# A cross-attention and channel-mix layer rewritten: plain fp32 products, scores by key, and new orders on all engines

## The chip, the cores and the metric

The kernel runs on the 8 NeuronCores of one Trainium2 chip. Each core takes 4 of the 32 batches and works alone; no data passes between cores. The metric is the device time of the slowest core in microseconds (us), of which the median over runs is given.

## The reference

A core computes for each of its 4 batches, with 256 tokens x, 77 keys y and 256 features:

```python
# cross-attention
xn     = layernorm(x)                      # no gain, eps 1e-5
x_proj = relu(xn @ W.T + b)                # 256 x 256
y_proj = relu(y @ W.T + b)                 # 77 x 256
scores = where(mask, -inf, x_proj @ y_proj.T)
x1     = x + softmax(scores) @ y
# channel mix
z      = layernorm(x1)
z_prev = z shifted by one token, zero in front
xr, xk = mu_r * z + (1 - mu_r) * z_prev, mu_k * z + (1 - mu_k) * z_prev
r      = sigmoid(xr @ W_r.T)
k_act  = square(relu(xk @ W_k.T))
out    = x1 + r * (k_act @ W_v.T)
```

## The kernel before, in words

A program is written for each engine: SP issues loads and stores, GpSimd (POOL), ScalarE (ACT), VectorE (DVE) and TensorE (PE) each run a list of steps in an order written out by hand at the end of its block, and semaphores tie them. P = 128 partitions, NB = 4 batches, TB = 2 tiles of 128 tokens a batch, C = 2 halves of the 256 features, K = 77 keys.

The first norm is not applied to x. `project_x(b)` multiplies the raw x (`xT`, features on partitions) with W into `u_bank[b]`, and `add_mean_bias(b)` adds minus the mean times the row sums of W, and the standard deviation times b, as a product of a few rows (`ms_rows` with `wb_rows`). The factor 1/std, which is positive, then goes through the relu into the scale of the exponential. The rows come about so: `stats1`, `moments1`, `add_eps1` on DVE, `std1_of` (a power) and `parts_ms` (a high and a low part) on POOL, `transpose_ms` on PE, `rows_ms` on ACT or DVE. The sums of the rows of W are made on ACT (`weight_sums`, with `w_nat`, a second copy of W loaded for it), cut in parts on ACT and POOL and turned by PE (`transpose_wb`).

Most products are split: an fp32 operand is cut in a high part of type fp32r and a low one, and a product is three fp32r products (`parts3`: high by high, high by low, low by high). This holds for `project_x`, `project_y`, `channel_r`, `channel_kv`, and `channel_k` of batch 1; the parts are made by `weight_high`, `weight_low`, `inputs_high`, `inputs_low`, `mix_high`, `mix_low`, `square_high`, `value_low` and others on ACT, DVE and POOL. Plain fp32 are `scores`, `attend`, and `channel_k` of batches 0, 2 and 3 (`PLAIN_K`).

`scores(b)` makes, for each tile of 128 tokens, a product of one mask row with ones and two products with 128 tokens as weights and 77 keys streaming, so that the scores of a token lie on one partition; `greatest`, `scale_greatest` (DVE) and `exponentials` (ACT) work on them. Then `transpose_prob`, `copy_probT`, `attend`, `residual1`, the second norm (`stats2`, `moments2`, `add_eps2`, POOL's `spread2`, `norm2`), `transpose_z`, `scale_z` (ACT) and `add_before` (DVE) for the token shift, `channel_k`, `relu_k`, the square, `channel_r`, `tanh_r`, `channel_kv`, `gate`, `residual2`, and the store. x in memory is laid out as 128 partitions x 8 tiles x 256, so that the two tiles of a batch are 2 KB out of every 8 KB.

PE begins with 10 products of zeros (`WARM`). Lines that the rows name: L485, L490 and L496 are the first norm's statistics and variance, L254 a power on POOL, L365 `copy_probT`, L382 `scale_z`, L596 `gate`, L602 `residual2` on DVE; on PE L711 to L713 are the three parts of a split product, L741 `project_x`, L748 `add_mean_bias`, L776 and L778 `scores` (mask, product), L786 `transpose_prob`, L794 `attend`, L825 a plain `channel_k`.

## Time and profile before

| | us |
|---|---|
| median of the runs shown | 67.47 |
| their lowest and highest | 67.16 and 67.88 |
| span of the profiled execution, slowest core | 65.1 |
| spans of its 8 cores | 59.7 to 65.1 |
| busy on the slowest core: PE, DVE, ACT, POOL | 53.1, 42.1, 30.3, 31.3 |

The profile is one execution. Its span goes from the first to the last instruction of a core; the execution's own time is not recorded beside it, so it is set against the runs shown, which include what lies around the span. PE busy is the time in which a product is under way, with ends that overlap; PEld is its load of weights. A row of a stretch has its borders, its length, the busy us (and instructions) of PE, PEld, DVE, ACT and POOL, the granted clock of PE as a share of 2.4 GHz, the busy share of the DMA engines and the GB/s they moved; "bank" is any of PE's eight output banks.

### The profile page before, as it was taken

The page shows a single profiled execution, that of the slowest core. Times are in us where ns is not written, and L with a number is a line of the kernel's source. Part 1 is how long each engine was busy: PE and PEld are TensorE (multiplying, and loading weights), DVE is VectorE, ACT ScalarE, POOL GpSimd, SP SyncE. Part 2 cuts the span into 40 slices and gives each one's busy share as a digit, 9 for nine tenths or more (in the row PEclk, how much of TensorE's full clock was granted, in tenths as well). Part 3 has the DMA queues.
Part 4 walks back from the last instruction along what each step waited for, and adds up shares of the span by engine and source line. Part 5 has one row for each costly group of instructions (what it writes and reads, how often), then busy time and mean ns, then how long its engine had stood idle before and what let it go on. Part 6 is the DMA issues. An engine that isn't in the chain of part 4 may idle for free.

```text
span 65.1 us, 1301 instructions; the slowest of 8 cores (59.7 to 65.1 us)
## 1 busy us (share of the span) xinstructions
PE 53.1 (82%) x303; PEld 43.9 (67%) x304; DVE 42.1 (65%) x121; ACT 30.3 (47%) x76; POOL 31.3 (48%) x51
## 2 busy tenths in 40 slices
PE   0999914999589999998999999997979999994000
PEld 0334904988378899685896789995859899983000
DVE  2320337033888389999849918989695999998400
ACT  0912073346115365036959907965929569600000
POOL 4959248904329887562200770887910525207000
PEclk9999998569999999999655579999999999999955
DMA  0678889899960000000000000000000000044491
GB/s 0 174 244 117 244 227 110 160 351 266 341 237 20 10 0 5 0 0 5 0 0 0 0 0 0 10 0 5 0 0 0 0 0 0 0 161 161 154 152 26
DMA packets 2895, 5.17 MB, mean 80 GB/s; under 512 B 379, under 2 KB 635, under 8 KB 2888
## 3 DMA queue, kind: packets, MB, share of 16 engines
q1 hardware_dynamic: 2824, 5.09, 30.3%
q8 instruction: 3, 0.05, 0.3%
q14 instruction: 4, 0.03, 0.2%
q0 software_dynamic: 64, 0.00, 0.1%
HBM read 4.04 MB, written 1.05 MB: 78 GB/s over the span
## 4 chain that ended last, share of the span: by engine, by line
PE 46%; DMA 17%; DVE 9%; issue 8%; SPq 6%; POOL 4%; DVEq 2%; ACT 1%; POOLq 0%; ACTq 0%
DMA x<-x_tok 17%; PE bank L825 11%; PE bank L778 7%; PE bank L711 5%; PE bank L713 4%; PE bank L712 4%; PE bank L794 4%; PE bank L808 3%; PE bank L741 3%; POOL rstd L254 3%; DVE xn L556 2%; DVE x L535 2%; PE bank L776 1%; DVEq L58 1%; PE bank L786 1%
## 5 line engine op out<-in xcount | busy, mean ns | idle before, releaser
L270 POOL TENSOR_TENSOR mix_r_lo<-mix_r,mix_r_hi 128x512 fp32r<-128x512 f32 x3 | 3.8, 1275 | 10.2 <-ACT mix_r_hi L387 5.4
L485 DVE BATCH_NORM_STATS2 bn<-x 128x6 f32<-128x256 f32 x8 | 3.0, 418 | 7.2 <-DMA x<-x_tok 7.1
L825 PE MATMUL bank<-mix_k,w 128*128 128x256 f32 x24 | 7.2, 464 | 0.1
L825 PEld LDWEIGHTS bank<-mix_k,w 128*128 128x128 f32 x24 | 5.5, 237 | 1.3 <-issue 0.4
L778 PE MATMUL bank<-yp,xp 128*128 128x77 f32 x32 | 6.2, 323 | 0.0
L869 PE MATMUL bank<-zeros 128*128 128x512 bf16 x10 | 4.4, 626 | 1.7 <-POOL zeros L211 1.7
L236 POOL TENSOR_TENSOR mv<-ve,half 128x2 f32<-128x2 f32 x4 | 3.0, 739 | 4.6 <-DVE ve L496 4.6
L778 PEld LDWEIGHTS bank<-yp,xp 128*128 128x128 f32 x32 | 4.9, 218 | 0.4
L382 ACT ACTIVATE mix_k<-bank,cols 128x256 f32<-128x256 f32 x8 | 3.4, 471 | 3.2 <-PE bank L808 3.2
L225 POOL TENSOR_TENSOR xT_lo<-xT,xT_hi 128x512 fp32r<-128x512 f32 x3 | 3.8, 1270 | 2.1 <-DVE ve L496 2.1
L276 POOL TENSOR_TENSOR k_lo<-k_act,k_hi 128x512 fp32r<-128x512 f32 x3 | 3.9, 1297 | 1.9 <-DVE k_act L580 1.9
L711 PE MATMUL bank<-w_hi,mix_r_hi 128*128 128x256 f32 x16 | 4.8, 298 | 0.0
L711 PE MATMUL bank<-w_hi,k_hi 128*128 128x256 f32 x16 | 4.7, 294 | 0.0
L280 POOL TENSOR_TENSOR w_lo<-w,w_hi 128x512 fp32r<-128x512 f32 x3 | 4.2, 1397 | 0.9 <-DVE w_hi L471 0.9
L535 DVE SCALAR_TENSOR_TENSOR x<-bank,inv_sum,x 128x256 f32<-128x256 f32 x8 | 3.5, 472 | 1.7 <-PE bank L794 1.7
L713 PE MATMUL bank<-w_hi,k_lo 128*128 128x256 f32 x16 | 4.5, 281 | 0.0
L712 PE MATMUL bank<-w_lo,k_hi 128*128 128x256 f32 x16 | 4.5, 281 | 0.0
L713 PE MATMUL bank<-w_hi,mix_r_lo 128*128 128x256 f32 x16 | 4.5, 280 | 0.0
L712 PE MATMUL bank<-w_lo,mix_r_hi 128*128 128x256 f32 x16 | 4.5, 280 | 0.0
L556 DVE TENSOR_SCALAR xn<-x,mv,rstd 128x256 f32<-128x256 f32 x6 | 3.9, 679 | 0.8 <-POOL rstd L254 0.7
L254 POOL TENSOR_TENSOR rstd<-ve,neg_half 128x2 f32<-128x2 f32 x4 | 3.1, 784 | 2.6 <-DVE ve L551 2.6
L349 ACT ACTIVATE xp<-bank 128x512 f32<-128x512 f32 x4 | 2.4, 593 | 4.2 <-PE bank L748 4.2
(110 smaller groups left out, 149.5 us busy)
## 6 DMA issues: line engine op xcount, KB each, us to landing
w<-w_in SPq DMA_DIRECT2D x4, 256.0 KB, 10.3
xT<-x_feat SPq DMA_DIRECT2D x4, 256.0 KB, 9.2
x<-x_tok SPq DMA_DIRECT2D x4, 256.0 KB, 10.7
out<-xp SPq DMA_DIRECT2D x3, 256.0 KB, 3.5
yT<-y_feat SPq DMA_DIRECT2D x1, 308.0 KB, 7.0
y<-y_tok SPq DMA_DIRECT2D x1, 308.0 KB
w_nat<-w_rows SPq DMA_DIRECT2D x1, 256.0 KB, 6.0
out<-xp SPq DMA_DIRECT2D x2, 128.0 KB, 3.5
```

The costliest lines, as they stand in the source:

```text
L225: pool.tensor_tensor(xT_lo[:, b], xT[:, b], xT_hi[:, b].bitcast(F32), ALU.subtract).then_inc(xT_lo_ready[b], 1)
L254: pool.tensor_tensor(rstd2[:, q], ve2[:, q], neg_half[:, q], ALU.pow).then_inc(rstd2_ready, 1)
L276: pool.tensor_tensor(k_lo[:, b], k_act[:, b], k_hi[:, b].bitcast(F32), ALU.subtract).then_inc(k_lo_ready[b], 1)
L280: pool.tensor_tensor(w_lo[:, m], w[:, m], w_hi[:, m].bitcast(F32), ALU.subtract).then_inc(w_lo_ready[m], 1)
L535: dve.scalar_tensor_tensor(x1[:, g, :], by_tile(attn_bank[b])[:, g % TB, :], inv_sum[:, g:g + 1], x[:, g, :], ALU.mult, ALU.add).then_inc( ...
L556: dve.tensor_scalar(xn2[:, g, :], x1[:, g, :], mv2[:, g, 0:1], rstd2[:, g:g + 1], ALU.subtract, ALU.mult).then_inc(xn2_ready[g], 1)
L711: pe.matmul(o, st_hi(c), mv_hi(c), start=(c == 0), stop=False)
L712: pe.matmul(o, st_hi(c), mv_lo(c), start=False, stop=False)
L713: i = pe.matmul(o, st_lo(c), mv_hi(c), start=False, stop=(c == chunks - 1))
L778: i = pe.matmul(o, xp[:, c, b * L + t * P:b * L + (t + 1) * P], yp[:, c, b * K:(b + 1) * K], start=False, stop=(c == C - 1))
L825: i = pe.matmul(o, w[:, WK, c, q], mix[K_][:, b, c], start=(c == 0), stop=(c == C - 1))
L869: i = pe.matmul(bank[0][:, :], zeros[:, 0:P], zeros[:, :], start=True, stop=True)
```

## The change

- Loads: x, and the output, are laid out batch by batch, so that a batch is one dense block of 256 KB. `w_nat` is no longer loaded. The small loads of `cols` (biases and mixing factors) and of the mask are issued by ACT, not by POOL.
- The row sums of W are made on PE: a product of a matrix with three columns of -1 with W (`weight_sums`), and the bias row by a product of `bias_parts` with the identity (`bias_rows`) into the same bank; DVE copies it (`rows_wb_high`) and puts the rounding error in its place (`rows_wb_low`). `ms_parts`, `ms_rows` and `wb_rows` have 128 rows, mostly zero, in place of 6, and DVE makes the parts, with 32 rows between them.
- All products but that of mean and bias are plain fp32 (`SPLIT_R` and `SPLIT_V` are off); all high and low parts but those of `wb_rows` and `ms_parts` go. The weight W_v is halved on ACT (`halve_value_weight`), where before this was done as its parts were made.
- Scores are made by key: 77 keys as weights, 256 tokens streaming. A copy out of the bank adds the mask (`mask_sT`, batches 0 and 1 on DVE, 2 and 3 on ACT), and PE turns the two tiles (`transpose_scores`). `greatest` and the rest stand as before.
- All eight `norm2` are on DVE; the square is on ACT; gates and residuals of batches 0 to 2 are one instruction for both tiles, on DVE; the residual of the first tile of batch 3 is on POOL.
- The orders on all engines are new, 6 warming products stand in place of 10, and the eight banks are given out anew, with waits of PE (`free`) ahead of each new use.

The core of the diff; lines that only rename are left out:

```diff
...
-PLAIN_K, PLAIN_R = (0, 2, 3), ()
-SPLIT_NORM = (0, 2)
-WARM = 10
...
+WARM = 6
+SPLIT_R, SPLIT_V = False, False
...
-    x_tok = dram("x_tok", [P, T, D])
+    x_tok = dram("x_tok", [NB, P, TB, D])
...
-    w_rows = dram("w_rows", [P, C, D])
-    mask = dram("mask", [1, NB * K], U8)
-    out = dram("out", [P, T, D], kind="ExternalOutput")
+    mask = dram("mask", [K, NB], U8)
+    out = dram("out", [NB, P, TB, D], kind="ExternalOutput")
...
-            sp.dma_start(w_nat[:, :, :], w_rows).then_inc(w_nat_loaded, 16)
...
+            load(w[:, XP], w_in[XP], w_loaded[XP])
+            load(xT[:, 0], x_feat[0], xT_loaded[0])
+            load(x[:, tiles(0)], x_tok[0], x_loaded[0])
+            load(yT[:, :, :], y_feat, yT_loaded)
...
+            pool.memset(minus_ones[:, 0:3 * 32:32], -1.0).then_inc(minus_ones_ready, 1)
...
+            std1(0)
+            std1(1)
+            std1(2)
+            std1(3)
+            spread2(0)
+            spread2(1)
+            spread2(2)
+            spread2(3)
+            residual2_last(0)
...
+            act.dma_start(cols[:, :, :], columns).then_inc(cols_loaded, 16)
+            act.dma_start(mask_u8[:, :], mask).then_inc(mask_loaded, 16)
...
+            def mask_sT(b):
+                act.wait_ge(mask_ready, 1)
+                act.wait_ge(attend1[b], SCORED)
+                act.activation(sT[:, b, :], sT_bank[b][0:K, 0:L], ACT.Identity,
+                               bias=mask_col[:, b:b + 1]).then_inc(attend1[b], 1)
...
+            def halve_value_weight():
+                act.wait_ge(w_loaded[WV], 16)
+                act.activation(w[:, WV], w[:, WV], ACT.Copy, scale=0.5).then_inc(w_hi_ready[WV], 1)
...
+            relu_yp(0)
+            rows_ms(0)
+            relu_yp(1)
+            relu_u(0)
+            rows_ms(1)
+            relu_u(1)
+            exponential(0, 0)
+            exponential(0, 1)
+            rows_ms(2)
+            copy_probT(0)
+            halve_value_weight()
+            relu_u(2)
+            exponential(1, 0)
+            rows_ms(3)
+            exponential(1, 1)
+            mask_sT(2)
+            copy_probT(1)
+            relu_u(3)
+            exponential(2, 0)
+            exponential(2, 1)
+            scale_z(0, 0, K_)
+            scale_z(0, 0, R_)
+            scale_z(0, 1, K_)
+            scale_z(0, 1, R_)
+            mask_sT(3)
+            exponential(3, 0)
+            exponential(3, 1)
+            relu_k(0)
+            square_k(0)
+            tanh_r(0)
+            copy_probT(3)
+            scale_z(1, 0, K_)
...
+            def bias_columns():
+                dve.wait_ge(cols_loaded, 16)
+                dve.wait_ge(bias_parts_ready, 1)
+                dve.tensor_copy(bias_parts[:, :, 1:3 * 32:32],
+                                cols[:, BIAS, :].unsqueeze(2).broadcast_to([P, C, 3])).then_inc(bias_parts_ready, 1)
+            def rows_wb_high():
+                dve.wait_ge(wb_done, 1)
+                dve.tensor_copy(wb_rows[:, :], wb_bank[:, 0:D]).then_inc(wb_rows_ready, 1)
+            def rows_wb_low():
+                low = slice(64, 96)
+                dve.wait_ge(wb_rows_ready, 1)
+                dve.tensor_tensor(wb_rows[low, :], wb_bank[low, 0:D], wb_rows[low, :].bitcast(F32),
+                                  ALU.subtract).then_inc(wb_rows_ready, 1)
+            def parts_high(b):
+                q = tiles(b)
+                parts = ms_parts[:, q, :].rearrange("p t (j r) -> p t j r", r=32)
+                dve.wait_ge(ms_pad_ready, 1)
+                dve.wait_ge(norm1[b], STD1)
+                dve.tensor_copy(parts[:, :, 0:3:2, 0:2].bitcast(F32R),
+                                mv1[:, q, :].unsqueeze(2).broadcast_to([P, TB, 2, 2])).then_inc(norm1[b], 1)
+            def parts_low(b):
+                q = tiles(b)
+                parts = ms_parts[:, q, :].rearrange("p t (j r) -> p t j r", r=32)
+                dve.wait_ge(norm1[b], HIGH1)
+                dve.tensor_tensor(parts[:, :, 1, 0:2], mv1[:, q, :], parts[:, :, 0, 0:2],
+                                  ALU.subtract).then_inc(norm1[b], 1)
...
+            bias_columns()
+            rest_of_mu()
+            prepare_mask()
+            stats1(0, 1)
+            stats1(0, 0)
+            moments1(0)
+            rows_wb_high()
+            rows_wb_low()
+            parts_high(0)
+            invert_std(0)
+            parts_low(0)
+            stats1(1, 0)
+            stats1(1, 1)
+            moments1(1)
+            stats1(2, 0)
+            parts_high(1)
+            parts_low(1)
+            stats1(2, 1)
+            invert_std(1)
+            moments1(2)
+            mask_sT(0)
+            parts_high(2)
...
+            add_before(1, 1, R_)
+            residual1(3, 1)
+            stats2(3, 0)
+            stats2(3, 1)
+            add_before(2, 0, K_)
+            moments2(3)
+            add_before(2, 1, K_)
+            add_before(2, 0, R_)
+            norm2(3, 0)
+            add_before(2, 1, R_)
+            norm2(3, 1)
+            gate(0)
+            residual2(0)
+            add_before(3, 0, K_)
+            add_before(3, 0, R_)
+            add_before(3, 1, K_)
+            gate(1)
+            add_before(3, 1, R_)
+            residual2(1)
+            gate(2)
+            residual2(2)
+            gate_last(0)
+            gate_last(1)
+            residual2_last(1)
...
+            def weight_sums():
+                pe.wait_ge(minus_ones_ready, 2)
+                pe.wait_ge(w_loaded[XP], 16)
+                for c in range(C):
+                    pe.matmul(wb_bank[:, 0:D], minus_ones[:, :], w[:, XP, c], start=(c == 0), stop=False)
+            def bias_rows():
+                pe.wait_ge(ident_ready, 2)
+                pe.wait_ge(bias_parts_ready, 2)
+                for c in range(C):
+                    i = pe.matmul(wb_bank[:, c * P:(c + 1) * P], bias_parts[:, c, :], ident[:, :], start=False, stop=(c == C - 1))
+                i.then_inc(wb_done, 1)
+            def project_y(e):
+                pe.wait_ge(w_loaded[XP], 16)
+                pe.wait_ge(yT_loaded, 16)
+                for c in range(C):
+                    i = pe.matmul(yp_bank[e][:, 0:NB * K], w[:, XP, c, e * P:(e + 1) * P], yT[:, c],
+                                  start=(c == 0), stop=(c == C - 1))
+                i.then_inc(yp_done[e], 1)
+            def project_x(b):
+                pe.wait_ge(w_loaded[XP], 16)
+                pe.wait_ge(xT_loaded[b], 16)
+                for c in range(C):
+                    for e in range(C):
+                        pe.matmul(u_bank[b][:, part(e)], w[:, XP, c, e * P:(e + 1) * P], xT[:, b, c],
+                                  start=(c == 0 and e == 0), stop=False)
+            def scores(b):
+                for e in range(C):
+                    pe.wait_ge(yp_ready[e], 1)
+                pe.wait_ge(attend1[b], RECTIFIED)
+                for c in range(C):
+                    i = pe.matmul(sT_bank[b][0:K, 0:L], yp[:, c, b * K:(b + 1) * K], xp[:, b, c],
+                                  start=(c == 0), stop=(c == C - 1))
+                i.then_inc(attend1[b], 1)
+            def transpose_scores(b):
+                pe.wait_ge(attend1[b], MASKED)
+                for t in range(TB):
+                    i = pe.transpose(s_bank[b][:, t * K:(t + 1) * K], sT[:, b, t * P:(t + 1) * P], ident[0:K, 0:K])
+                i.then_inc(attend1[b], 1)
+            def channel_k(b):
+                pe.wait_ge(w_loaded[WK], 16)
+                pe.wait_ge(mix_ready[K_][b], MIXED)
+                for e in range(C):
+                    for c in range(C):
+                        i = pe.matmul(k_bank[b][:, part(e)], w[:, WK, c, e * P:(e + 1) * P], mix[K_][:, b, c],
+                                      start=(c == 0), stop=(c == C - 1))
+                i.then_inc(key[b], 1)
...
+            weight_sums()
+            bias_rows()
+            project_x(0)
+            project_y(0)
+            free((wb_rows_ready, 2))
+            transpose_ms(0)
+            project_y(1)
+            add_mean_bias(0)
+            free((norm1[0], ROWS1))
+            project_x(1)
+            free((attend1[0], RECTIFIED))
+            transpose_ms(1)
+            free((yp_ready[1], 1))
+            scores(0)
+            add_mean_bias(1)
+            free((attend1[0], MASKED))
+            transpose_scores(0)
+            free((norm1[1], ROWS1))
+            project_x(2)
+            free((attend1[1], RECTIFIED))
+            transpose_prob(0, 0)
+            free((yp_ready[0], 1))
+            transpose_ms(2)
+            transpose_prob(0, 1)
+            free((prob_ready[0], TB))
+            scores(1)
+            add_mean_bias(2)
+            free((attend2[0], COPIED_P))
+            attend(0, 0)
+            free((attend1[1], MASKED))
+            transpose_scores(1)
+            attend(0, 1)
+            free((attend1[2], RECTIFIED))
+            transpose_ms(3)
...
+            channel_kv(0, 1)
+            transpose_z(2, 0)
+            transpose_z(2, 1)
+            channel_k(1)
+            channel_r(1)
+            channel_k(2)
+            channel_r(2)
+            transpose_z(3, 0)
+            channel_kv(1, 0)
+            transpose_z(3, 1)
+            channel_kv(2, 0)
+            channel_kv(1, 1)
+            channel_kv(2, 1)
+            channel_k(3)
+            channel_r(3)
+            channel_kv(3, 0)
+            channel_kv(3, 1)
```

## Rows read from the trace of the kernel before

**Rows 1.** Spans of the cores, with the mean granted clock of TensorE

```profile
core 6: 65.1 us, clock 0.897
core 7: 64.2 us, clock 0.949
```

**Rows 2.** Stretches, core 6: length; PE, PEld, DVE, ACT, POOL busy; clock; DMA; GB/s

```profile
27.00:31.00 4.00, 3.67 (x24) 2.74 (x23) 3.67 (x15) 1.70 (x4) 1.63 (x4) 1.00 0.01 2
31.00:35.00 4.00, 3.90 (x17) 3.28 (x18) 2.80 (x11) 3.06 (x10) 0.35 (x1) 0.53 0.00 0
35.00:38.00 3.00, 3.00 (x8) 2.37 (x8) 2.51 (x8) 2.53 (x9) 1.58 (x2) 0.50 0.00 0
```

**Rows 3.** The same in two stretches, core 7

```profile
13.00:17.00 4.00, 3.84 (x18) 3.32 (x18) 1.70 (x7) 2.26 (x5) 3.07 (x9) 0.57 1.07 225
17.00:58.30 41.30, 39.54 (x264) 34.03 (x262) 35.33 (x103) 24.54 (x62) 20.55 (x28) 1.00 0.08 29
```

**Rows 4.** Timeline of TensorE, core 7: start us, length us, what

```profile
18.30 0.64 PE L741 MATMUL bank<-xT_lo,w_hi 128*128 128x256 f32 x4
...
57.98 0.28 PE L713 MATMUL bank<-w_hi,k_lo 128*128 128x256 f32 x1
```

**Rows 5.** Timeline of VectorE, core 7; the last row is from core 6

```profile
9.89 0.75 DVE L485 BATCH_NORM_STATS2 bn<-x 128x6 f32<-128x256 f32 x2 [5.31 <-DMA x<-x_tok]
...
11.04 0.17 DVE L496 TENSOR_SCALAR ve<-mv 128x2 f32<-128x2 f32 x1
...
58.37 0.42 DVE L596 SCALAR_TENSOR_TENSOR th<-th,bank 128x256 f32<-128x256 f32 x1 [0.25 <-PE bank L713]
58.71 1.11 DVE L602 TENSOR_TENSOR xp<-th,x 128x256 f32<-128x256 f32 x2
...
7.58 0.75 DVE L485 BATCH_NORM_STATS2 bn<-x 128x6 f32<-128x256 f32 x2 [3.34 <-DMA x<-x_tok]
```

**Rows 6.** DMA issues, core 7, us to landing last; the last row is from core 6

```profile
xT<-x_feat SPq DMA_DIRECT2D x4, 256.0 KB, 9.4
x<-x_tok SPq DMA_DIRECT2D x4, 256.0 KB, 9.5
...
out<-xp SPq DMA_DIRECT2D x2, 128.0 KB, 3.6
cols<-columns POOLq DMA_DIRECT2D x1, 3.0 KB, 8.4
mask_u<-mask POOLq DMA_DIRECT2D x1, 0.3 KB, 8.5
...
cols<-columns POOLq DMA_DIRECT2D x1, 3.0 KB, 4.4
```

**Rows 7.** Chain that ended last, core 6: start us, length us, what

```profile
18.93 0.14 PE bank L776
19.07 0.60 PE bank L778 x4
19.67 0.43 PE bank L748 x2
...
22.85 0.22 PE bank L786 x2
...
23.97 0.86 PE bank L794 x4
...
49.95 3.45 PE bank L825 x16
...
53.52 0.12 PE bank L712
```

**Rows 8.** Groups of instructions by line and form, core 6: busy us, mean ns

```profile
L382 ACT ACTIVATE mix_k<-bank,cols 128x256 f32<-128x256 f32 x8 | 3.4, 471 | 3.2 <-PE bank L808 3.2
...
L254 POOL TENSOR_TENSOR rstd<-ve,neg_half 128x2 f32<-128x2 f32 x4 | 3.1, 784 | 2.6 <-DVE ve L551 2.6
...
L365 ACT ACTIVATE probT<-bank 77x256 f32<-77x256 f32 x4 | 1.5, 382 | 4.2 <-PE bank L786 4.2
```

1021 lines of the change are left out of this document (419 added, 602 removed).

## The prediction

> **What bounds the kernel now.** I read the spans of the cores first [rows 1]: the slowest is core 6 with 65.1 us, then core 7 with 64.2, and their granted clocks differ (0.897 against 0.949). Core 6 runs TensorE (PE) at 1.2 GHz from just after 31 to 38 us [rows 2]; core 7 shows nothing of the kind behind 17 us [rows 3]. So two things make a slow core here, a late start and a stretch at 1.2 GHz, and I make the sum on core 7, which has only the first. The profiled span of 65.1 us stands against a median of 67.47 for the runs shown, so 2.4 us (2.1 to 2.8 over the runs) lie around the span; they are added at the end.
>
> Second, the stretches of core 7 [rows 3]: from 17 to 58.3 us PE is busy for 39.5 of 41.3 us, VectorE (DVE) for 35.3, ScalarE (ACT) for 24.5, GpSimd (POOL) for 20.6. PE is the bound there, DVE a close second. Third, PE's own timeline [rows 4]: it ends project_x(1) at about 18.8 and its last product at 58.26. That gives three stages: A, start to the end of project_x(1), 18.8 us, paced by loads and the mean/bias chain; B, 39.5 us, paced by PE; and a tail of 5.9 us of gate, residual and store [rows 4, 5].
>
> **Prices.** From the chain of core 6 [rows 7]: sixteen plain fp32 instructions take 3.45 us at 2.4 GHz, 0.216 each, and a plain product of 256 columns is two of them, 0.43 us. Attending costs the same (four in 0.86), a mean and bias pair 0.43. One instruction of a split product is 0.12, three make 0.355. Of the old scores, a tile costs 0.14 for the mask and 0.60 for four instructions of 77 columns: 0.74. A transpose is 0.11.
>
> **Stage B, PE's work.** Before, by these prices: scores 8 tiles x 0.74 = 5.9; project_x(2) and (3), 1.42 each with a zero product of some 0.2, 3.2; k 3 x 1.73 + 1.42 = 6.6; r and kv 4 x 1.42 = 5.7 each; attend 8 x 0.43 = 3.45; 30 other transposes with those of xn2 a little dearer, 3.6; mean and bias 3 x 0.43 = 1.3. Sum 35.4, so 4.1 of the 39.5 us are waits and gaps. After: scores by key are two products of 256 columns a batch, 0.86, and two transposes, 0.22: 4 x 1.08 = 4.3 (-1.6). project_x is 4 x 0.43 = 1.73 a batch (+0.3 in all). k all plain (+0.3), r (+1.25), kv (+1.25): 12 x 1.73 = 20.7. The rest stands; the 128 rows in place of 6 don't change the columns that stream. Sum 36.9: **+1.5 us of work on PE**.
>
> What pays for it is on the other engines. DVE loses 16 operations of 512 or more columns (high and low parts, two squares), each between the 0.42 of a gate of 256 columns [rows 5] and twice that, so 7 us or more, and gains two masked copies, two normalizations and small ones, some 3; ACT loses two W sums, three input or weight parts, four high squares and more, and gains the same sort of copies; POOL keeps eight powers of 0.78 [rows 8] and one residual. As PE is the bound, this is worth only what it takes off PE's waits. I walked the new order by hand with the durations of before. PE arrives ahead of its data at these places: transpose_scores(0), which has only add_mean_bias(1) between it and the scores while a masked copy (0.38 for 77x256 [rows 8]) and two hand-overs run, 0.25; transpose_ms(3), behind relu_u(2), which is queued on ACT behind halve_value_weight and so behind the load of the last weight, 0.3 (0 to 1.5, the load decides); transpose_z(0), at the end of DVE's residual, statistics, POOL's power and the normalization, 0.4; transpose_scores(3), where four scalings of 0.47 [rows 8] and the masked copy stand on ACT beside 1.7 us of PE work, 0.5; transpose_z(1), 0.5; transpose_z(2), 0.2; channel_k(2), which waits for DVE's add_before behind the moments of batch 3, 0.35. That is 2.5. Small gaps between groups and what a walk misses I take at 1.2, for 3.7 in all, near the 4.1 of before; the bounds are 2.5 and 6.5. **Stage B becomes 36.9 + 3.7 = 40.6, +1.1 us** (-0.1 to +3.9).
>
> **Stage A.** The keys' load no longer has a high and a low part to wait for, the W sums need no load, and warming up ends sooner (6 products instead of 10), hidden under the first load either way. What is left is the norm chain. On core 7 the statistics start at 9.89, when x of batch 0 lands, and the variance stands at 11.21 [rows 5]; POOL's power adds 0.78 [rows 8] and a hand-over, the two part steps on DVE some 0.2 each with theirs: 2.7 us after the landing the parts are ready. Then transpose_ms(0) 0.22, project_y(1) 2 x 0.52 (308 columns) with ACT's copy beside it, mean and bias 0.43, project_x(1) 1.73: the stage ends 6.1 us behind the landing at 2.4 GHz. Two small loads now gate it too: cols, for bias_rows, which PE runs ahead of project_x(0), and the mask, for which DVE waits ahead of its first statistics. They landed 8.4 and 8.5 us behind their issue on core 7 and 4.4 for cols on core 6 [rows 6]; moved from POOL's queue to ACT's, ahead of its table load, they are issued about 1 us sooner, and I take them to land no later than x, at a cost of 0.3 for PE, which still has bias_rows and both first projections to do behind cols.
>
> When does x land? The change takes w_nat out of the queue but it stood behind x of batch 0; the keys and all later loads gain by it. The layout makes x of a batch one dense 256 KB block. Whether that helps is not in the trace: the bounds are nothing, 9.89, and what core 6 shows for the same load, 7.58 [rows 5]. I take 8.7, the middle, since the packets stay 2 KB but the pitch of 8 KB goes. With 1.2 GHz granted for 3.4 of the 4 us from 13 to 17, as the mean of 0.57 has it [rows 3], and taken at the same times, the stage ends at 17.7 for a landing at 9.89 (gain 1.1), at 16.3 for 8.7 (gain 2.5), and at 14.1 for 7.58 (gain 4.7). With the cost of cols and rounding towards the safe end: **-1.8 us** (-0.5 to -4).
>
> **Tail.** Behind PE's last product stand a gate of 0.42, two residuals in 1.11, stretched while POOL runs its own for batch 2 [rows 5], and two issues, then 3.6 us to landing [rows 6]. After, POOL does the residual of the first half early and that of batch 2 is long over, so gate 0.42, residual 0.41, issue, landing: **-0.8 us** (-0.4 to -1.3, if dense stores land sooner).
>
> **Sum**: 64.2 - 1.8 + 1.1 - 0.8 = 62.7 us of span, and 65.1 with the 2.4 around it.
>
> **The rivals.**
> - *The loads were the trouble.* If dense x lands on all cores as on core 6 now, stage A gains about 3.7 (cols included) instead of 1.8: 60.8, 63.2 us. For it: a load of the same bytes landed 2.3 us apart on two cores [rows 5], and x is what the norm chain starts from. Against: over its four loads core 7 has 9.5 us to landing for x and 9.4 for xT, which is dense already [rows 6].
> - *Clock.* A core is again granted 1.2 GHz in the middle. Core 6 lost half of 6.8 us so, 3.4 us, behind a stretch in which PE was busy 3.67 of 4 us [rows 2]. The change puts four pairs of transposes more, and the waits at transpose_z(0) and transpose_scores(3), into the same stage. On a core with an early start it gives 64.5, 66.9 us. **This is also the slower side**: on a late core it gives 62.7 + 3.4 = 66.1, 68.5 us; it decides from one core on, and all are exposed.
> The Trainium skill (TensorE: Matmul & The Clock Gate, Part 4: PE-mode transpose) says that a transpose does not count as PE being busy for the clock, though the profile shows it as busy. By that rule the added transposes speak against this change; the row of core 6, busy for 92% and yet throttled next, agrees with it, but does not separate transposes from short products.
> - *DVE as the bound.* residual, statistics, normalization and eight add_before of a batch pair stand in one strict order; if the waits of stage B reach 6.5 us, it is 65.5, 67.9 us.
> - *Nothing comes of it*: cols or the mask land late (10 us or more, as now on core 7) and take stage A's gain, and B's work takes the tail's: 67.5 us.
>
> **How the numbers follow.** Chances: forecast 0.40, loads 0.17, clock on an early core 0.15, clock on a late core 0.12, DVE 0.12, nothing 0.04. A measurement of this kernel tells a change from none at about 1%, 0.7 us: faster below 66.8, slower above 68.15. Forecast and loads are faster but for a small part, and so is nearly half of the early-core case: 0.64. Late-core clock and a third of DVE are slower: 0.17. The rest, 0.19, is the same. For the range I leave out a tenth on each side: the best of the loads case below 62.8, the clock on a late core above 67.9.
>
> **What would show it.** The first statistics on DVE at 8.7 or earlier on the late cores; project_x(1) over at about 16.7; from there to the last product 40.6 us, with L825-like pairs at 0.216 an instruction and the waits at the seven places named; no w_hi, xT or mix parts; under 1 us between the last product and the last store's issue. I'm wrong if the small loads on ACT's queue land behind x, if DVE shows almost no idle time between 20 and 45 us, or if the clock of any core falls behind 20 us.

## The result, and the profile after

Runs of the changed kernel have a median of 60.81 us (60.05 to 62.60), those of the kernel before beside them 67.34 us (67.16 to 67.88): a ratio of 0.8998, with a 95% interval of 0.8873 to 0.9123. The forecast was 65.1 us with a range of 62.8 to 67.9, so the sign was right and the size was not: 6.5 us came off where 2.4 were expected, and the time lies below the range. The profiled execution took 60.73 us. Medians are over all executions; the ratios leave out those in which the cores of one die were disturbed or that took over 1.5% longer than the fastest of their kernel.

The cores first (span, mean granted clock), where the kernel before had 65.1 and 0.897, 64.2 and 0.949 [rows 1]:

```profile
core 4: 59.2 us, clock 0.993
...
core 6: 57.1 us, clock 1.000
core 7: 57.6 us, clock 1.000
```

All eight lie between 57.1 and 59.2 us, at a mean clock of 0.992 to 1.000. Next the slowest core, number 4, in the three stages of the prediction (length; busy PE, PEld, DVE, ACT, POOL; clock; DMA; GB/s):

```profile
0.00:15.00 15.00, 11.99 (x42) 7.77 (x42) 5.64 (x22) 3.39 (x6) 2.87 (x13) 1.00 0.77 216
15.00:56.10 41.10, 38.96 (x188) 30.38 (x188) 27.66 (x92) 22.06 (x56) 4.76 (x7) 1.00 0.09 34
56.10:59.20 3.10, 0.00 (x0) 0.00 (x0) 0.84 (x2) 0.00 (x0) 0.10 (x1) 0.87 0.24 85
```

The clock is at 1.00 in both long stages; in core 7 of before it was 0.57 from 13 to 17 us [rows 3]. The ends of the stages are read from TensorE's (PE's) timeline:

```profile
7.93 1.97 PE L698 MATMUL bank<-xT,w 128*128 128x256 f32 x8 [0.92 <-DMA xT<-x_feat]
...
13.05 1.89 PE L698 MATMUL bank<-xT,w 128*128 128x256 f32 x8
...
54.95 1.10 PE L787 MATMUL bank<-w,k_act 128*128 128x256 f32 x4
```

The second row is project_x(1): it is over at 13.05 + 1.89 = 14.94, the last product at 54.95 + 1.10 = 56.05 (before, these two last groups start at 18.30 and 57.98 [rows 4]). So stage A takes 14.9 us, stage B 41.1, the tail 3.1. VectorE (DVE) of the same core, first statistics, then the end:

```profile
8.55 0.75 DVE L417 BATCH_NORM_STATS2 bn<-x 128x6 f32<-128x256 f32 x2 [1.85 <-DMA x<-x_tok]
...
56.16 0.42 DVE L549 SCALAR_TENSOR_TENSOR th<-th,bank 128x256 f32<-128x256 f32 x1 [0.82 <-PE bank L787]
56.68 0.42 DVE L559 TENSOR_TENSOR gated<-th,x 128x256 f32<-128x256 f32 x1
```

x of batch 0 has landed at 8.55 on this core, the latest of the eight; the others start their statistics at 7.2 to 8.1. Before, four cores had 7.5 to 7.9 and four 9.8 to 10.35 [rows 5]. The last gate and residual are 0.42 each, the 1.11 of [rows 5] is gone. Stores and small loads, us to landing last, against 3.6 and 8.4 [rows 6]:

```profile
out<-gated SPq DMA_DIRECT2D x3, 256.0 KB, 2.0
...
out<-gated SPq DMA_DIRECT2D x2, 128.0 KB, 1.7
cols<-columns ACTq DMA_DIRECT2D x1, 3.0 KB, 3.1
```

What PE waited for on this core (total, times, longest):

```profile
PE bank L698 <- DMA xT<-x_feat: 0.9, 1, 0.9
PE bank L728 <- DVE sT L459: 0.6, 1, 0.6
PE bank L705 <- DVE ms_parts L439: 0.5, 1, 0.5
PE bank L740 <- ACT probT L275: 0.4, 1, 0.4
PE bank L728 <- issue: 0.3, 2, 0.2
```

L728 is transpose_scores, L705 transpose_ms, L740 attend: behind the warming products, whose own zeros PE awaits for 1.7 us at the start, the waits are few, and none is longer than 1 us. Before, on core 7, one wait stood out, that for the high part of the keys, which VectorE made:

```profile
PE bank L758 <- DVE yT_hi L480: 4.4, 1, 4.4
```

The change removes this part. The chain of work that ended last goes through the landing of x of batch 1 (17% of the span) and then through PE (65%).

### The profile page after: what moved, and what is told of

It reads as the page before. It is cut to its first block, busy times and chain, and to the rows that moved or that the text cites. A ratio compares the mean times of both kernels' runs of the same rounds, so it can differ in the third digit from the quotient of the medians.

```text
span 59.2 us, 1129 instructions; the slowest of 8 cores (57.1 to 59.2 us)
## 1 busy us (share of the span) xinstructions
PE 50.9 (86%) x230; PEld 38.1 (64%) x230; DVE 34.2 (58%) x115; ACT 25.5 (43%) x62; POOL 7.7 (13%) x20
## 4 chain that ended last, share of the span: by engine, by line
PE 65%; DMA 17%; SPq 5%; issue 4%; DVE 3%; ACT 1%; DVEq 0%; ACTq 0%
DMA x<-x_tok 17%; PE bank L787 12%; PE bank L755 12%; PE bank L773 12%; PE bank L721 7%; PE bank L740 7%; PE bank L698 6%; SPq L151 5%; PE bank L747 3%; PE bank L728 2%; PE bank L733 2%; PE bank L705 1%; DVE sT L459 1%; DVE th L549 1%; DVE gated L559 1%
## 5 line engine op out<-in xcount | busy, mean ns | idle before, releaser
L698 PE MATMUL bank<-xT,w 128*128 128x256 f32 x32 | 7.7, 384 | 1.0 <-DMA xT<-x_feat 0.9
L787 PE MATMUL bank<-w,k_act 128*128 128x256 f32 x32 | 8.1, 386 | 0.1
L773 PE MATMUL bank<-w,mix_r 128*128 128x256 f32 x32 | 7.6, 381 | 0.0
L698 PEld LDWEIGHTS bank<-xT,w 128*128 128x128 f32 x32 | 5.8, 190 | 2.0 <-issue 1.4
L773 PEld LDWEIGHTS bank<-w,mix_r 128*128 128x128 f32 x32 | 5.9, 190 | 1.1 <-issue 0.3
L787 PEld LDWEIGHTS bank<-w,k_act 128*128 128x128 f32 x32 | 5.7, 190 | 1.4 <-issue 0.7
L514 DVE SCALAR_TENSOR_TENSOR mix_k<-bank,rest_mu,mix_k 128x255 f32<-128x255 f32 x8 | 3.8, 480 | 3.8 <-ACT mix_r L289 3.8
L740 PE MATMUL bank<-y,probT 77*128 77x256 f32 x16 | 4.9, 397 | 0.4 <-ACT probT L275 0.4
L197 POOL TENSOR_TENSOR mv<-ve,half 128x2 f32<-128x2 f32 x4 | 2.8, 692 | 15.5 <-DVE ve L425 15.5
L721 PE MATMUL bank<-xp,yp 128*77 128x256 f32 x16 | 4.2, 387 | 0.1
L514 DVE SCALAR_TENSOR_TENSOR mix_r<-bank,rest_mu,mix_r 128x255 f32<-128x255 f32 x8 | 3.8, 476 | 0.0
```

The lines of the kernel that those rows point to most:

```text
L514: dve.scalar_tensor_tensor(mix[i][:, b, c, 1:L], z_bank[b][c][:, 0:L - 1], rest_mu[:, i, c:c + 1], mix[i][:, b, c, 1:L], ALU.mult, ALU.add ...
L698: pe.matmul(u_bank[b][:, part(e)], w[:, XP, c, e * P:(e + 1) * P], xT[:, b, c], start=(c == 0 and e == 0), stop=False)
L721: i = pe.matmul(sT_bank[b][0:K, 0:L], yp[:, c, b * K:(b + 1) * K], xp[:, b, c], start=(c == 0), stop=(c == C - 1))
L740: i = pe.matmul(by_tile(attn_bank[b])[:, t, :], probT[:, TB * b + t, :], y[:, b, :], start=True, stop=True)
L773: i = pe.matmul(o, mix[R_][:, b, c, q], w[:, WR, c], start=(c == 0), stop=(c == C - 1))
L787: i = pe.matmul(o, k_act[:, b, c, q], w[:, WV, c], start=(c == 0), stop=(c == C - 1))
```

## The experiments

For each run I give the median, and how often the clock fell: the number of core runs (one core in one execution) with a mean granted clock below 0.972, out of all. The mean includes the stretch behind the last product, where PE has nothing to do, which costs it some 0.02. By this count nearly all core runs of the kernel before fell (282 of 288), and 1 of 32 of the kernel after. The counts quoted in some expectations used slightly other limits. "Held" cores are the rest. Where the text says when a clock fell, it is that of the profiled execution of the run. The theory was that dense loads and a clock that no longer falls explain what the prediction missed; the rivals were the removed load, the small loads' queue, the stores' timing, and less waiting for split parts.

**1. Dense loads taken back.** The kernel after with x laid out as before (and the host side to match; the output stays dense):

```diff
-    x_tok = dram("x_tok", [NB, P, TB, D])
+    x_tok = dram("x_tok", [P, T, D])
...
-            load(x[:, tiles(0)], x_tok[0], x_loaded[0])
+            load(x[:, tiles(0)], x_tok[:, tiles(0)], x_loaded[0])
```

> The kernel after, with x in token layout as before (a batch is 2 KB out of every 8 KB). Layout theory: the first statistics begin at 7.5 to 10.3 us on the eight cores as before, not at 7.2 to 8.6, and the slowest core loses 1 to 2 us, ratio to before about 0.92 to 0.93. Rival, that the landing of x depends on how much is in the queue and not on its pitch: first statistics stay below 8.7 us and the time within 0.5 us of the kernel after, ratio about 0.90.

Measured: 63.34 us (62.78 to 63.83), 2.5 more than the kernel after; 19 of 48 fell. First statistics at 9.4 to 10.5 on four cores again; core 1, on VectorE's timeline:

```profile
9.76 0.75 DVE L417 BATCH_NORM_STATS2 bn<-x 128x6 f32<-128x256 f32 x2 [4.21 <-DMA x<-x_tok]
```

Three cores of the profiled execution fell to 1.2 GHz for some 3.4 us, from 12.2, 12.3 and 15.4 us on. Ahead of that PE had waited 3.4 and 3.35 us for the keys, a dense load that stands in the queue behind x of batch 0, and 2.8 us for the mean and bias parts of batch 1. The layout of x brings late landings, also of what is loaded behind it, and these cost clock too.

**2. Dense loads alone.** The kernel before with the same edit the other way round, for its four loads:

```diff
-            sp.dma_start(x[:, tiles(0)], x_tok[:, tiles(0)]).then_inc(x_loaded[0], 16)
+            sp.dma_start(x[:, tiles(0)], x_tok[0]).then_inc(x_loaded[0], 16)
```

> The kernel before with one part of the change: x laid out batch by batch, so that a batch is one dense block; nothing else. Putting the old layout back into the kernel after cost 2.4 us. Layout theory: the first statistics begin between 7.2 and 8.7 us on all cores, keys land 1 to 2 us earlier, and the kernel before gains 1.5 to 2.5 us, about 65.3 us, ratio 0.97. Rival, that the old kernel waits for its part chains and not for x: under 0.5 us.

Measured: 63.73 us (62.81 to 64.49) against 67.53 (65.07 to 68.26), that is 3.8 us from six changed lines. The 65.07 is the lowest of 36 executions of the kernel before; the next is 66.03. Statistics begin at 6.5 to 8.3. The loads that were dense already gain too: from issue to landing xT takes 7.3 to 8.4 us over the cores (6.9 to 9.7 before) and the keys 6.2 to 7.1 (6.5 to 9.2). The clock still fell in 25 of 32.

**3. Dense stores too.**

```diff
-                sp.dma_start(out[:, tiles(b)], gated[:, tiles(b)]).then_inc(stored, 16)
+                sp.dma_start(out[b], gated[:, tiles(b)]).then_inc(stored, 16)
```

> The same, and the output dense too. With the strided output costing only 0.2 us in the kernel after, the store layout should give less than 0.3 us beyond dense x, and the last stores should still take 3.4 us or so to land, as five stores fall within 5 us. Rival: landing falls to 2 us and the time by 1.5 us more.

Measured: 62.88 us (62.08 to 63.74), another 0.85 between medians whose ranges overlap. The last stores land in 1.9 to 2.2 us, against 2.7 to 3.5 in the run of 2: that is the rival's landing, with a gain between the two cases. 23 of 32 fell. Its profiled execution has both kinds of core:

```profile
core 0: 57.8 us, clock 0.992
core 1: 60.0 us, clock 0.943
core 2: 61.0 us, clock 0.958
```

Core 0 kept its clock and is as fast as the kernel after; its last product even ends at 53.73. Over all executions the median of held cores is 57.8 here and 57.6 in the kernel after. So of the 2.1 us between the two kernels, the clock has nearly all. The equal spans are a sum, though: stage A, stage B and tail take 14.9, 38.9 and 4.1 us on core 0 here, and 13.9, 40.2 and 3.1 on core 6 of the kernel after. Its stage B is longer by 1.3 us, near the 1.5 us of dearer products in the price list, and its shorter stage A and tail pay that back. The run also prices the early fall: with x there at 6.7 to 7.95 us, stage A ends at 14.8 to 15.1 on the three cores that kept their clock in it and at 16.2 to 16.6 on the four that fell.

**4. Strided stores in the kernel after.**

```diff
-            sp.dma_start(out[0], gated[:, tiles(0)]).then_inc(stored, 16)
+            sp.dma_start(out[:, tiles(0)], gated[:, tiles(0)]).then_inc(stored, 16)
```

> The kernel after, with the output laid out as before (128 partitions x 8 tiles, so a batch is 2 KB out of every 8 KB and a tile 1 KB out of every 8 KB). Layout theory: the last stores land in 1.7 us after and took 3.6 before because of the pitch; put back, they land in 3.4 or more and the time rises by 1.7 to 2 us, ratio to before about 0.93. Rival, that stores were slow before because three were close together (batch 2 and two tiles within 2 us, with GpSimd's late residual): landing stays at 1.7 to 2.2 and the time rises by less than 0.5 us, ratio about 0.905.

Measured: 61.09 us (60.28 to 61.90), landing in 1.8 to 1.9 us (128 KB) and 2.4 to 2.6 (256 KB). Only 0.3 us, within noise: the rival holds.

**5. Dense stores, but bunched**: that of batch 0 waits for batch 2, those of batches 1 and 2 go behind the first tile of batch 3.

```diff
+            sp.wait_ge(out_ready[2], 1)
             sp.dma_start(out[0], gated[:, tiles(0)]).then_inc(stored, 16)
```

> The kernel after, with its stores held back so that all five are issued close together as before: batches 0 and 1 have to wait for batch 2, and batches 1 and 2 for the first tile of batch 3. Bunching theory: the last stores then queue behind 0.5 MB and land 3.4 us or more behind their issue in place of 1.7, and the time rises by 1.5 to 2.5 us, to about 62.8. Rival: the landing time of a store does not depend on the ones ahead; time rises by less than 0.7 us, which is the two issues more ahead of the last tiles.

Measured: 61.88 us (61.52 to 63.08), 1.1 more than the kernel after, landing in 2.1 to 2.5 us (128 KB). That lies between the two cases: bunching costs something, but not the 3.4 us of landing. The kernel before issues its stores so, on core 7 (queue of SP: start, length, what):

```profile
55.28 4.33 SPq L203 DMA_DIRECT2D out<-xp  x3
59.70 0.87 SPq L206 DMA_DIRECT2D out<-xp  x2
```

against, in the kernel after on core 4:

```profile
45.55 0.34 SPq L168 DMA_DIRECT2D out<-gated  x1
51.68 0.34 SPq L170 DMA_DIRECT2D out<-gated  x1
53.08 0.33 SPq L172 DMA_DIRECT2D out<-gated  x1
56.27 0.33 SPq L174 DMA_DIRECT2D out<-gated  x1
57.18 0.33 SPq L176 DMA_DIRECT2D out<-gated  x1
```

The 128 KB stores land in 1.7 to 1.8 us when spread and dense, 1.8 to 1.9 spread and strided, 1.9 to 2.5 bunched and dense (this run and the kernels before with dense tensors), and 2.5 to 3.6 bunched and strided (the kernel before and runs 2 and 8, in which the cores differ much): neither pitch nor bunching costs much alone, together they take half as long again, and on some cores twice as long.

**6. The removed load put back** (256 KB of w_nat, unused, behind x of batch 0).

```diff
+            load(w_nat[:, :, :], w_rows, w_nat_loaded)
```

> The kernel after, with the 256 KB load of the second copy of W put back at its old place behind x of batch 0 (nobody uses it). Queue theory: keys and everything behind land 0.8 to 1.1 us later; as the chain of the slowest core runs through x of batch 1, which lands then at about 15.4 instead of 14.45 us, the time rises by 0.8 to 1.2 us, ratio about 0.915. Rival: the loads have slack and the time moves by less than 0.3 us.

Measured: 62.34 us (61.11 to 64.45), 1.1 more for the lowest execution and 1.5 for the median; 1 of 32 fell. Held cores 58.5, 0.9 more than without, in the 0.8 to 1.2 of the queue theory.

**7. cols and mask issued by POOL.**

```diff
-            act.dma_start(cols[:, :, :], columns).then_inc(cols_loaded, 16)
+            pool.dma_start(cols[:, :, :], columns).then_inc(cols_loaded, 16)
```

> The kernel after, with cols and the mask issued by GpSimd right behind its first memset, as before. Theory of the small loads: from GpSimd's queue cols lands 4.4 to 8.4 us behind its issue (3.1 from ScalarE's), so the bias rows and with them the first projection come 1 to 4 us later on some cores, TensorE waits longer, falls to 1.2 GHz behind that, and the slowest core loses 1 to 3 us, ratio 0.92 to 0.95. Rival: they land below 7 us on all cores, x is still last, and the time moves by less than 0.3 us.

Measured: 61.36 us (60.59 to 62.21), +0.5, with ranges that overlap; held cores 58.4, 0.8 more; 3 of 32 fell. ACT's queue is a small gain, and less than the theory's 1 to 3 us.

**8. Zeros in the wait for the keys, kernel before.** PE waits there while VectorE makes the high part of y.

```diff
             project_x(0, HL)
+            for _ in range(12):
+                pe.matmul(bank[4][:, :], zeros[:, 0:P], zeros[:, :], start=True, stop=True)
```

> The kernel before, with twelve products of zeros put where TensorE waits for the keys, behind project_x(0) (their bank is overwritten later). Clock theory: before, every core is granted 1.2 GHz for 3.4 us or more from 11 to 13 us on, behind this wait; with the wait filled the clock stays up and the stage from the keys to project_x(1) shortens by up to 1.7 us on the cores with a late start; the time falls by 0.7 to 1.5 us, ratio 0.98 to 0.99. Rival, that loads and part chains pace this stage, whatever the clock: the clock stays up and the time moves by less than 0.4 us.

Measured: 67.73 us (67.24 to 68.05), no gain. The fall of 11 to 13 us is gone, and five cores fell at 16.4 to 19.8 us instead, for up to 13.6 us (22 of 32 fell in all). Neither case had that.

**9. The same with 8 zeros, in the kernel of 3.**

```diff
+            for _ in range(8):
+                pe.matmul(bank[4][:, :], zeros[:, 0:P], zeros[:, :], start=True, stop=True)
```

> The kernel before with dense x and output (62.88 us, cores whose clock never fell ended at 57.8 and 58.0 us of span, the others at 59.8 to 61.0) plus 8 products of zeros where TensorE waits for the keys. Clock theory (the last 2 us between that kernel and the kernel after are a clock that falls behind the waits of stage A): if the zeros keep the granted clock at 1.00 on all cores, spans of 57.5 to 58.8 and 59.5 to 60.7 us. Rival A (a fall is only put off, as it was with strided loads): the clock falls for 3.4 us or more on some core behind 14 us, 62.3 to 64 us. Rival B (the last 2 us are work, not clock): clock at 1.00 everywhere and still 62 us or more.

Measured: 62.89 us (62.40 to 63.41), ratio to before 0.9485 (0.9294 to 0.9675). 15 of 32 fell. In the profiled execution no core fell before 26 us and four fell there for 6.8 us. Rival A: the early fall went, a late one came, and nothing was won against 62.88.

**10. channel_k(1) and channel_r plain, kernel before with dense tensors**; fourteen steps that make parts go.

```diff
-PLAIN_K, PLAIN_R = (0, 2, 3), ()
+PLAIN_K, PLAIN_R = (0, 1, 2, 3), (0, 1, 2, 3)
```

> The kernel before with dense x and output, and channel_k(1) and all channel_r as plain fp32 products; all their high and low parts go. Price-list theory (TensorE is the bound, a plain group of 1.73 us stands in place of 1.42): 5 x 0.31 = +1.5 us of work, which the parts that go give back only where TensorE waited for them: +0.5 to +1.5 us against the 62.88 of the same kernel with split products, 63.4 to 64.4. Rival (VectorE, GpSimd and ScalarE with their parts were what TensorE waited for): waits fall by as much or more than the work grows, 62.0 to 62.9, spans of unthrottled cores 57 to 58.

Measured: 62.42 us (61.60 to 63.50), ratio to before 0.9342 (0.9111 to 0.9573). The ranges of this run and of 3 overlap, but the cores are no slower, though PE has some 1.5 us more work by the price list: held cores 57.5 against 57.8, and 8 of 32 fell against 23. From 17 to 53 us PE is busy for 34.6 us on cores 0 and 6 of the run of 3 and for 35.4 to 35.5 on the held cores here. So 0.8 to 0.95 of the 1.5 us went into time in which PE had idled, and the rival holds; the profile names few of these waits, so that the parts caused them is argued and not read. The median of the slowest spans fell by 0.9 us (61.2 to 60.3), but what lies around the span is 2.1 to 2.4 us in this kernel, against 1.5 to 1.7 in nearly all others; I can't explain that part.

**11. A gap made in the kernel after.**

```diff
             project_x(0)
+            pe.wait_ge(x_loaded[1], 16)
             project_y(0)
```

> The kernel after, but TensorE waits for x of batch 1 (landing at 11 to 14 us) ahead of project_y(0), so that it stands idle for some us in stage A. Clock theory: the clock of some or all cores falls to 1.2 GHz for 3.4 us or more behind the gap (granted clock near 0.5 in stretches at 11 to 17 us), and the time rises by the delay of stage A and by about half of the throttled time: 63 to 66 us, mean clocks 0.93 to 0.98. Rival (what kept the clock in the kernel after is not the lack of gaps): clock 1.00 on all cores, and the time rises by the delay alone, 0.5 to 2.5 us, 61.3 to 63.3.

Measured: 64.22 us (62.35 to 65.22), 13 of 40 fell. Core 3, in stretches:

```profile
12.00:14.00 2.00, 0.00 (x0) 0.00 (x0) 1.49 (x7) 0.00 (x0) 0.70 (x1) 1.00 1.07 320
14.00:18.00 4.00, 3.93 (x11) 2.71 (x11) 2.52 (x13) 0.81 (x2) 0.80 (x2) 0.57 0.73 210
```

PE stands idle for 3.8 us and is then granted 1.2 GHz for most of the next 4. A wait in stage A can bring the fall back. In this execution the two cores that fell (0 and 3) had waited longest, 3.3 and 3.8 us; the six others, 1.3 to 3.0 us, kept the clock.

**12. x of batches 1 and 2 ahead of xT**, a try at a faster version, since the chain goes through x of batch 1.

```diff
+            load(x[:, tiles(1)], x_tok[1], x_loaded[1])
             load(xT[:, 1], x_feat[1], xT_loaded[1])
-            load(x[:, tiles(1)], x_tok[1], x_loaded[1])
```

> The kernel after, with x of batches 1 and 2 loaded ahead of xT of the same batches. The chain of what ended last goes through the landing of x of batch 1 (up to 14.45 us). Theory (that landing paces the second batch): x(1) lands about 1 us sooner, 0.3 to 1.0 us faster: 59.8 to 60.5. Rival (xT(1) is as late by then and project_x(1) waits instead, or TensorE has enough other work): within 0.3 us of 60.8.

Measured: 61.36 us (59.69 to 61.61), 2 of 32 fell; held cores 57.5 against 57.6. No difference that these runs can tell: neither case is shown.

The clock was still open: what keeps it in the kernel after? Six more runs.

**13. Zeros and plain products together**, in the kernel of 3.

```diff
-PLAIN_K, PLAIN_R = (0, 2, 3), ()
+PLAIN_K, PLAIN_R = (0, 1, 2, 3), (0, 1, 2, 3)
...
+            for _ in range(8):
+                pe.matmul(bank[4][:, :], zeros[:, 0:P], zeros[:, :], start=True, stop=True)
```

> The kernel before with dense x and output, channel_k and channel_r all plain, and 8 products of zeros in TensorE's wait for the keys. With the zeros alone the early fall of the clock went and one of 6.8 us between 26 and 36 us came on half of the cores; with plain products alone 10 of 32 core runs fell. Theory 1 (waits of stage A bring the early fall, split products the late one): at most 3 of 32 core runs with a mean clock under 0.98, 60.5 to 61.6 us. Rival (a fall is only put off, whatever the products): 10 or more of 32 core runs fall, behind 15 us, 62 to 63.5 us.

Measured: 63.38 us (62.11 to 66.03), 14 of 48 fell, in the profiled execution at 17.5, 17.7 and 27.7 us for 6.8 us each. Theory 1 fell, and the rival holds.

**14. channel_r split again in the kernel after**, parts on ScalarE and GpSimd.

```diff
-SPLIT_R, SPLIT_V = False, False
+SPLIT_R, SPLIT_V = True, False
```

> The kernel after with channel_r as split products again, their parts made by ScalarE and GpSimd. The price list alone: 4 x 0.31 = 1.25 us less work on TensorE. Theory 1 (split products bring the late fall of the clock): it falls to 1.2 GHz behind 26 us on a quarter or more of the core runs, 61.5 to 64 us. Price-list rival (TensorE's work is what counts): 59.6 to 60.5 us, clocks as before. Third case (parts load ScalarE and GpSimd, and TensorE waits for them): clocks as before, 60.8 to 62.5 us, held cores at 57.6 to 59 us.

Measured: 68.43 us (67.30 to 69.70), 7.6 us slower, far outside all three cases. Of PE's waits on core 4:

```profile
PE bank L677 <- POOL mix_r_lo L210: 6.3, 4, 2.0
```

and the step it waits for, on POOL (busy us, mean ns):

```profile
L210 POOL TENSOR_TENSOR mix_r_lo<-mix_r,mix_r_hi 128x512 fp32r<-128x512 f32 x4 | 5.3, 1314 | 14.6 <-ACT mix_r_hi L299 14.6
```

A part of 512 columns is 1.31 us on POOL and stands at the end of scaling, add_before and the high part. An order that has no room for it pays it in full, four times, and 13 of 40 fell, in the profiled execution behind these waits (at 35 and 45 us on three cores). The count is too low here: in a span of 64 us one fall of 3.4 us leaves a mean of 0.973, as core 2 had, and 11 more core runs show 0.973 or 0.974. I did not tune an order for it, so this prices split parts in this order, not at their best.

**15. Keys projected plain** in the kernel of 10: VectorE's parts of y go, for which PE waited 0.8 to 2.6 us in the run of 10 and 1.8 to 3.2 in that of 3. The wait, on PE's timeline of the kernel of 3, core 1:

```profile
10.09 0.80 PE L758 MATMUL bank<-yT_hi,w_hi 128*128 128x308 f32 x4 [2.00 <-DVE yT_hi L480]
```

```diff
-            keys_high()
...
-            project_y(((w_hi, yT_hi),))
+            project_y(0)
```

> The kernel before with dense x and output, plain channel_k and channel_r, and the keys projected plain, so that VectorE's high and low parts of the keys go, for which TensorE waited 2.0 to 2.6 us in stage A. Theory (that wait brings the fall of the clock at 10 to 14 us, 10 of 32 core runs without this edit): at most 3 of 32 core runs with a mean clock under 0.97, slowest cores 57.5 to 59 us, 60 to 61.3 us, the time of the kernel after. Rival (the fall comes of something else: the short split products of project_x, or the warming): 8 or more of 32 fall, 61.5 to 62.5 us.

Measured: 62.92 us (61.95 to 65.31), ratio to before 0.9250 (0.9146 to 0.9355), but 16 of 40 fell; held cores 57.6. The rival holds on the count. In the profiled execution the early fall is gone and two cores fell at 26.7 and 27.0 us, for 6.8 us each. In the run of 3 the length of this wait did not sort the cores either: 1.76 us came ahead of a fall, 2.42 did not. Core 2 in stretches, and PE's timeline just ahead of the fall:

```profile
20.00:26.50 6.50, 6.50 (x44) 5.42 (x42) 5.59 (x21) 3.03 (x9) 1.79 (x6) 1.00 0.01 3
26.50:33.50 7.00, 6.90 (x29) 5.67 (x29) 4.38 (x16) 5.07 (x18) 0.72 (x1) 0.54 0.00 0
```

```profile
25.58 0.21 PE L757 MATMUL bank<-mask_row,ones 1*128 1x77 bf16 x1
25.72 0.67 PE L759 MATMUL bank<-yp,xp 128*128 128x77 f32 x4
26.32 0.20 PE L757 MATMUL bank<-mask_row,ones 1*128 1x77 bf16 x1
26.45 0.67 PE L759 MATMUL bank<-yp,xp 128*128 128x77 f32 x4
```

PE shows as busy for the whole stretch ahead and is throttled all the same. What it does there are transposes, attending, split products of project_x, and at the end the old scores: one-row mask products and products of 77 columns, which the kernel after has replaced by products of 256 columns. In the profiled executions of all kernels with the old order (before, 2, 3, 8 to 10, 13, 15 and 16) eleven core runs begin a fall between 26.7 and 31.2 us, in this neighbourhood. The kernel after and its variants have none there. Whether the short products are the cause was not tried.

**16. 6 warming products in the kernel of 10.**

```diff
-WARM = 10
+WARM = 6
```

> The kernel before with dense x and output and plain channel_k and channel_r, warmed by 6 products of zeros in place of 10. Theory (the wait for the keys' parts brings the fall): as with 10, 7 to 13 of 32 core runs under 0.97, 62 to 62.8 us. Rival (the warming zeros bring it): at most 3 of 32 fall, 60.3 to 61.5 us.

Measured: 63.27 us (61.79 to 64.60), 8 of 32 fell, as with 10, though the time lies above both cases; in the profiled execution three cores fell at 9.0 to 11.3 us and two at 28.1 and 29.5.

**17. 10 warming products in the kernel after.**

```diff
-WARM = 6
+WARM = 10
```

> The kernel after with 10 warming products in place of 6. They end 1.8 us later, about when the first weight has landed: no cost to 0.3 us. Theory (the waits bring the falls): clocks held as before, 60.6 to 61.4 us. Rival (more zeros bring a fall): 5 or more of 32 core runs under 0.97, 61.5 to 63 us.

Measured: 61.16 us, ratio to before 0.8976 (0.8881 to 0.9071), 1 of 32 fell. One execution of the four took 177.41 us; see the last section. Without it the median is 60.65, and 1 of 24 fell. More warming does not bring the falls.

**18. Zeros in the kernel after**, ahead of project_y(0).

```diff
             project_x(0)
+            for _ in range(8):
+                pe.matmul(yp_bank[0][:, :], zeros[:, 0:P], zeros[:, :], start=True, stop=True)
```

> The kernel after with 8 products of zeros (0.22 us each at 2.4 GHz, 1.7 us in all) between project_x(0) and project_y(0), where TensorE waits 0.2 to 1.0 us for the keys. Theory A (zeros only delay): clocks held, +0.5 to +1.6 us, 61.3 to 62.4. Theory B (the zeros themselves bring the late falls that the kernels before with zeros had at 16 to 36 us): a quarter or more of the core runs fall for 3.4 to 6.8 us, slowest cores 61 to 63.5 us, 62.5 to 65 us.

Measured: 60.65 us (60.08 to 61.46), ratio to before 0.8982 (0.8895 to 0.9068), 0 of 32 fell. Held cores 58.4, 0.8 more: the zeros delay and do nothing to the clock, as in Theory A; that the median is not higher than the kernel after's, where 61.3 or more was expected, is scatter in the slowest core. So zeros by themselves don't bring the late falls of 8, 9 and 13. Those behind 26 us also come without zeros, in the old order of products; those at 16 to 20 us were seen only with zeros in the old order.

## Why the prediction was wrong, point by point

By the prediction's own stages, on the slowest core (A 14.9, B 41.1, tail 3.1 us, 1.5 around), the forecast of 17.0, 40.6, 5.1 and 2.4 missed by -2.1, +0.5, -2.0 and -0.9 us.

*Stage A, a failed step: "-1.8 us (-0.5 to -4)" was -3.9, at the edge of its bounds.* The term that failed is the clock. The prediction kept 1.2 GHz for 3.4 us inside the stage, "taken at the same times", which is 1.5 us of its sum (16.3 against 8.7 + 6.1 = 14.8). In the kernel after no core fell in the profiled execution: PE's wait of 4.4 us for the high part of the keys, ahead of that fall, is gone with the part, and the prediction, which named the part as gone, did not ask what that does to the clock. Experiment 3 has the same price, 14.8 to 15.1 against 16.2 to 16.6. Another 0.7 us were the cost of cols, of which no wait of PE shows anything, and rounding "towards the safe end". The landing of x was close on the core that decides: 8.7 taken, 8.55 measured, and from there to the end of project_x(1) 14.94 - 8.55 = 6.4 us where 6.1 were worked out "at 2.4 GHz". Together 1.5 + 0.7 + 0.15 - 0.3 make the 2.1. That the middle of two bounds came out right is luck, and on the other seven cores, at 7.2 to 8.1, it was too late.

What the layout is worth was judged too low all the same: 3.8 us by itself (experiment 2), 2.5 us taken back in the new kernel (1), clock included. The argument against it in the prediction, that xT was dense and as slow, was weak: its 9.4 is a median of four loads that share a queue with strided ones, and with x dense they land sooner too (2). The rival "the loads were the trouble" named a mechanism that the runs confirm, and was still 2.4 us short: it had nearly all of stage A's gain, but the tail and what lies around the span as in the forecast.

*The tail, a failed step: "-0.8 us (-0.4 to -1.3)" was -2.8, outside its bounds.* The gate and residual went as foretold (0.42 and 0.42 at 56.16 and 56.68). The mis-sized term was the landing, kept at 3.6 and found at 1.7. Experiments 3 to 5 say why: stores that are both strided and bunched are slow, and the change makes them dense and spreads them.

*Around the span: 2.4 should have been about 1.6.* I set a profiled span of 65.1 against other executions. In every execution of the kernels before (36) and after (4) that has both, time and span lie 1.5 to 1.7 apart. That error made the forecast 0.8 us too late by itself.

*Stage B's sum was near: 40.6 forecast, 41.1 on core 4 and 40.4 on core 1.* The price list held: eight plain instructions in 1.89 us of project_x(1), which end to end are the 1.73 foretold, and four in 1.10 at the end. Taking the list's 36.9 off 41.1 leaves 4.2 us of waits and gaps, beside 3.7. The places were mostly wrong: of the seven named, only transpose_scores(0) shows a wait (0.6, where 0.25 was put). The others above 0.2 us are at transpose_ms(1) (0.5) and attend(1, 0) (0.4), which the walk did not have; those that it put at transpose_ms(3), transpose_z and channel_k(2) don't show, and at transpose_scores(3) only 0.15 does. So that the total came out near is in part luck. In the old order some 0.9 of the 1.5 us of dearer products went into time in which PE had idled (10).

*The clock.* The runs show two falls that have to be told apart. The early one begins at 9 to 15.5 us. It came on all eight cores in the profiled execution of before, on six in run 2 and on five in run 3; on none in the four runs of the old order that fill or remove PE's wait for the keys' part (8, 9, 13, 15); and it is back in the new order with longer waits (three cores in 1, two in 11), and on one core each in 7 and 12, with waits of 1.1 to 1.8 us. The late one, from 26 us on, is what the rival had, in the middle of stage B and on the slower side. The kernel after has neither in its profiled execution (1 of 32 core runs fell in all, 0 of 32 with zeros), while nearly every core run of before fell, and 8 of 32 to 25 of 32 with dense tensors. The prediction treated the late fall as something that the change could add, and kept the early one; both were costs of the kernel before, and without them the slowest core gains about 2 us (60.81 against 62.88 at equal held cores). The Trainium skill (TensorE: Matmul & The Clock Gate, Part 4: PE-mode transpose) was weighed against the change for its added transposes. The kernel after has eight transposes of scores more and two of row sums less (40 against 34) and keeps its clock, so the added transposes did not bring the fall that I gave the rule a chance for. Experiment 15 has a stretch with many transposes that shows PE busy for 6.5 of 6.5 us and is throttled next; it does not separate transposes from short products.

*What stays open* is which products of the old order bring the late fall, and why a wait of one length brings the early fall on one core and not on another. Waits of PE (11), warming (16, 17), zeros (18) and the split of channel_k and channel_r (10, 13) are tried and don't explain it by themselves; the old scores, and the split project_x and channel_kv, are not.

## What to carry to other kernels

When eight cores load at once, look at how late the first load lands on each core before pricing anything else, and lay out in one block what is loaded or stored in one piece: six changed lines were worth more than half of this rewrite (3.8 of 6.5 us, by medians). Compare held cores with held cores: two kernels can take the same time on a core that keeps its clock (57.8 and 57.6 us) and still differ by 2 us in the slowest core, because the clock falls in one of them and not in the other. When a change removes a long wait of PE, ask whether a stretch at 1.2 GHz behind it goes too. A wait that is filled with products of zeros did not save the clock here, as the order behind it lost it; and work that is cheap on its own engine (a part of 1.3 us on POOL) costs nearly in full when PE's next product waits for it (6.3 us of waits for four such parts).

## What the runs showed of the hardware that was not expected

- The pitch of loads. Rows of 2 KB at a pitch of 8 KB, read by eight cores at once, land up to 2.5 us later on half of the cores than the same rows in one block, and on the other half no later (7.5 to 7.9 and 9.8 to 10.35 before; 7.2 to 8.55 after). Dense loads in the same queue are held up with them (experiment 2). The Trainium skill (DMA: Bandwidth & Descriptors, Latency and other measured facts) tells of row pitches of 512 KiB and more in memory that cost up to half of the rate, and advises padding or contiguous tiles. Its pitches are far larger than this one; the direction agrees, and no run here varied the pitch.
- In one execution of experiment 17 every plain instruction took 0.82 us in place of 0.216, from the start to the end, at a granted clock of 1.00. PE's timeline of core 0 (its span was 175.7 us):

```profile
30.64 6.88 PE L698 MATMUL bank<-xT,w 128*128 128x256 f32 x8
```

  Against 1.89 for the same eight in the kernel after. VectorE was busy for 34.2 us on that core, as on core 4 of the kernel after, so the other engines were not slower. The Trainium skill (TensorE: Matmul & The Clock Gate, Part 1: The HAM clock gate) mentions a clock seen at a quarter for more than 50 us and warns that the records of the gate may be wrong; a factor of 3.8 at a recorded 1.00 is near to that. It came once in all executions and has no bearing on the comparison.
